# Experts stage: gates and the last up projection taken sooner; embedding: weight loads behind other patch tiles

## The diff under test

In the experts stage, the gates of the next pair are found, weighed and added up in steps 10, 11 and 12 instead of 11, 12 and 13, and TensorE turns them in step 14 instead of 15. The scaling and the split of the piece of the next layer's weights move from steps 9 and 10 to 12 and 13. The last up projection of a pair is issued ahead of the next pair's down projection of step 2 instead of behind it, and VectorE's residual in that step ahead of `weigh`.

In the embedding, the four raw weights (`a_o`, `a_v`, `a_qk`, `f_hash`, in this order) are loaded behind the patch tiles 2, 3, 5 and 8 instead of 2, 3, 4 and 5. Their seven chunks (two of `a_o`, one of `a_v`, three of `a_qk`, one of `f_hash`) are split behind the tiles 0, 1, 3, 5, 6, 7 and 8 instead of 0 to 6.

```diff
-    front = [(3, ("xT",)), (5, ("hash",)), (7, ("sim",)), (15, ("wT",))]
+    front = [(3, ("xT",)), (5, ("hash",)), (7, ("sim",)), (14, ("wT",))]
...
             def slot(p):
                 for t in range(NT):
+                    if t == LAG - 1 and not p.first:
+                        up(p.shift(-1), NT - 1)
                     down(p, t)
                     for use in banks.step(p, t):
                         shared(p, use, None if p.last else p.shift(1))
                     if t >= LAG:
                         up(p, t - LAG)
-                    elif not p.first:
+                    elif t < LAG - 1 and not p.first:
                         up(p.shift(-1), t + NT - LAG)
...
-                    if t == 10:
+                    if t == 13:
                         act.wait_ge(scale_set, p.val(1, 1))
                         split.high(act, p, late["split"], scale_now[:, 0:1])
...
-                    weigh(p, t)
                     if t == LAG - 1 and not p.first:
                         residual(p.shift(-1))
+                    weigh(p, t)
...
-                    if t == 9:
+                    if t == 12:
                         if not p.first:
                             dve.wait_ge(split.used, p.val(1, 0))
                         dve.tensor_copy(scale_now[:], cell(late["scales"], p)).then_inc(scale_set, 1)
-                    if t == 10:
+                    if t == 13:
                         dve.wait_ge(scale_set, p.val(1, 1))
                         split.low(dve, p, late["split"], scale_now[:, 0:1])
...
+                        if t == 10:
+                            find_hits(p.shift(1))
                         if t == 11:
-                            find_hits(p.shift(1))
+                            gate_hits(p.shift(1))
                         if t == 12:
-                            gate_hits(p.shift(1))
-                        if t == 13:
                             sum_hits(p.shift(1))
                             low_gates(p.shift(1))
...
+    LOADED, SPLIT = (2, 3, 5, 8), (0, 1, 3, 5, 6, 7, 8)
...
     def after(n):
-        return chunks[n:n + 1]
+        return [chunk for tile, chunk in zip(SPLIT, chunks) if tile == n]
...
             for n in range(2, NT):
                 patch(n)
-                if n - 2 < len(weights):
-                    src, raw, _, raw_in = weights[n - 2]
+                if n in LOADED:
+                    src, raw, _, raw_in = weights[LOADED.index(n)]
                     sp.dma_start(raw[:], src).then_inc(raw_in, 16)
```

## The program it belongs to

```python
# embedding: 36 patches of 768 values per image -> 256; then a class row and 77 word rows: 114 rows per image
proj = jnp.einsum('bnk,dk->bnd', patches, W) + b
out = jnp.concatenate([cls, proj], axis=1) + pos_embedding
...
# experts (first layer's FFN): 64 experts of width 32, 4 chosen per row
h = jnp.einsum('btd,pd->btp', x, hasher_w)
sim = jnp.einsum('btp,np->btn', h, keys)
vals, idx = jax.lax.top_k(sim, TOP_K)
w = jax.nn.softmax(vals, axis=-1)
for k in range(TOP_K):
    proj = jax.nn.silu(jnp.einsum('btd,btdp->btp', x, values_down[idx[..., k]]))
    out = out + jnp.einsum('btp,btpd->btd', proj, values_up[idx[..., k]]) * w[..., k:k + 1]
return x + out * scale
```

## Baseline

| what | value |
|---|---|
| median of 2 runs | 1454.25 us (1454.18 to 1454.32) |
| the profiled execution's own time | 1452.09 us |
| its span | 1450.1 us |
| granted TensorE clock, mean over the span | 0.974 |
| TensorE matmuls busy | 1349.7 us, 93% of the span |
| VectorE busy | 1075.8 us, 74% |
| ScalarE busy | 980.6 us, 68% |
| GpSimd busy | 471.7 us, 33% |

### Its profile

The page is one execution under the profiler, slowest core; times in us unless marked ns, Lnnn a source line. Parts: engine busy times, 40 slices in busy tenths (PEclk is TensorE's granted clock), DMA queues, the critical chain, the costliest instruction groups (busy, mean ns, idle before and its releaser), DMA issues. The chain is left out here.

```text
span 1450.1 us, 40446 instructions
## 1 busy us (share of the span) xinstructions
PE 1349.7 (93%) x14425; PEld 1159.6 (80%) x14434; DVE 1075.8 (74%) x2356; ACT 980.6 (68%) x3470; POOL 471.7 (33%) x534
## 2 busy tenths in 40 slices
PE   7799999999489999999998999999999999987887
PEld 6588888887389999999997788888888888875754
DVE  2588888887477777777774577777777777774988
ACT  2499999998347544444445587777777777782965
POOL 4255565444212121212120123222222322223955
PEclk9899999999799999999999999999999999997999
DMA  9101111000200000000000000000000000000002
GB/s 242 50 28 37 38 38 38 29 29 1 79 9 16 7 14 8 14 7 14 7 7 1 2 2 1 0 0 0 0 0 0 0 0 0 0 2 1 0 20 84
DMA packets 17997, 29.93 MB, mean 21 GB/s; under 512 B 3832, under 2 KB 8664, under 8 KB 17816
## 3 DMA queue, kind: packets, MB, share of 16 engines
q1 hardware_dynamic: 15544, 26.13, 6.1%
q0 software_dynamic: 1536, 2.53, 0.6%
q10 hardware_dynamic: 864, 0.59, 0.2%
HBM read 24.27 MB, written 3.74 MB: 19 GB/s over the span
## 5 line engine op out<-in xcount | busy, mean ns | idle before, releaser
L1219 ACT ACTIVATE f_silu<-f_psD 128x228 f32<-128x228 f32 x256 | 92.1, 360 | 176.7 <-PE f_psD L277 175.1
L720 ACT ACTIVATE a_E<-a_E,a_rmax 114x114 f32<-114x114 f32 x512 | 191.9, 382 | 22.9 <-DVE a_rmax L836 22.9
L1349 DVE TENSOR_TENSOR f_hid<-f_silu,f_psW 128x228 f32<-128x228 f32 x256 | 99.6, 389 | 85.4 <-ACT f_silu L1219 68.4
L793 POOL TENSOR_TENSOR a_E<-a_E,a_rinv 114x912 f32<-114x912 f32 x64 | 111.2, 1738 | 143.5 <-DVE a_rinv L857 143.5
L877 DVE TENSOR_TENSOR a_qkT_low<-a_psM,a_qkT_high 128x456 f16<-128x456 f32 (+1 forms) x192 | 119.4, 623 | 38.3 <-ACT a_qkT_high L683 26.6
L793 POOL TENSOR_TENSOR f_x<-f_x,a_rinv 114x912 f32<-114x912 f32 x64 | 108.7, 1709 | 118.4 <-DVE a_rinv L857 118.4
L275 PE MATMUL a_psM<-a_xT_high,a_late_high 128*128 128x228 f16 x512 | 136.1, 266 | 9.3 <-DVE a_qkT_low L877 7.3
L683 ACT ACTIVATE a_qkT_high<-a_psM 128x456 f16<-128x456 f32 (+1 forms) x160 | 87.1, 545 | 84.9 <-PE a_psM L277 78.6
L718 ACT ACTIVATE f_x<-f_x 114x114 f32<-114x114 f32 x512 | 144.0, 288 | 0.0
L275 PE MATMUL f_psU<-f_late_high,f_hid_high 128*114 128x256 bf16 x512 | 142.2, 278 | 1.0 <-DVE H L1369 0.2
L277 PE MATMUL f_psU<-f_late_high,f_hid_low 128*114 128x256 bf16 x512 | 139.8, 273 | 0.0
(11 more groups left out here) (257 smaller groups left out, 4308.3 us busy)
## 6 DMA issues: line engine op xcount, KB each, us to landing
a_next_piece<-f_late_dram SPq DMA_DIRECT2D x16, 256.0 KB, 2.7
a_after_piece<-a_late_dram SPq DMA_DIRECT2D x16, 256.0 KB, 2.9
f_next_piece<-a_late_dram SPq DMA_DIRECT2D x16, 256.0 KB, 2.7
out_dram<-H SPq DMA_DIRECT2D x32, 114.0 KB
f_x<-patches_dram SPq DMA_DIRECT2D x9, 384.0 KB, 11.9
raw_a_qk<-a_qk_dram SPq DMA_DIRECT2D x1, 1024.0 KB, 15.5
tok_W<-tok_W_dram SPq DMA_DIRECT2D x2, 384.0 KB, 4.1
f_x<-f_gate_dram SPq DMA_DIRECT2D x1, 768.0 KB, 4.6
```

The source lines that it names most:

```text
L720: m = act.activation(x, x, ACT.Exp, bias=rmax[d][0:S, n:n + 1], accum_out=total)
L793: pool.tensor_tensor(E[d][0:S], E[d][0:S], rinv[d][0:S, :].unsqueeze(2).to_broadcast([S, 8, S]), ALU.mult).then_inc(scaled, 1)
L1219: act.activation(act_s[j % 2][:].rearrange("p s k -> p (s k)"), psD[j % 2][:, 0:PAIR], ACT.Silu).then_inc(silu_done, 1)
L1349: dve.tensor_tensor(hid[j % 2][:].rearrange("p s k -> p (s k)"), act_s[k][:].rearrange("p s k -> p (s k)"), psW[k][:, 0:PAIR], ALU.mult).t ...
```

## On the chip

The edit saved 1.0% of the run time.

| | kernel before | kernel after |
|---|---|---|
| first comparison, 2 runs each, median | 1454.25 us | 1438.96 us |
| ratio, 95% interval | | 0.9895 (0.9852 to 0.9937) |
| the profiled execution's own time | 1452.09 us | 1438.99 us |
| its span | 1450.1 us | 1437.0 us |
| granted TensorE clock, mean | 0.974 | 0.977 |

A forecast was written before the change was run, and what follows sets the result against it. TensorE was taken to bound the experts stage, with VectorE and ScalarE waiting for it. 1454.25 less 7.5 us (15 seams) and 2 us (embedding) gave 1444.75, forecast as 1445 us, between 1438 and 1453.

The forecast's parts named there:

- The copy of the gates in front of a pair's first down projection: Seam between expert pairs: gates turned a step sooner give the copy a whole step to hide in, 0.2 to 0.3 us a seam.
- The earlier hits: Experts: gates ready for hits moved from 515.68 to about 514.3 us, since hits need only the indices, copied before the gates end.
- The residual in front of step 3's up projection: Experts seam: a wait of 0.28 us each should go, as the residual gets some 0.7 us more.
- the sum of 0.5 us a seam: Experts: gates' copy and residual gaps together, about 0.5 us at each of 15 seams, 7.5 us in all.
- the experts' term: Experts stage: short gaps at 15 seams between pairs go, 7.5 us gained.
- The strongest way to the other side: Experts: VectorE falls behind in steps 12 and 13, TensorE waits some 0.4 us a seam beyond what it saves; 1458 us.
- The embedding's 2 us: Embedding: the 3.52 us TensorE stall before the sixth patch tile shrinks with the 1 MB weight behind that tile; 2 us gained.
- the stop would move to the seventh patch tile: Embedding: with the 1 MB weight behind the sixth patch tile, the seventh waits behind that weight.
- VectorE and ScalarE would be kept busy with splits up to the last tile: Embedding: the chain from VectorE through ScalarE's split and back stays busy up to the last tile; 2 us gain counted overall.

## Afterwards

### Why the prediction was right, and where its steps failed

The forecast was 1445 us, 9.5 less than before, between 1438 and 1453, from short gaps at the seams between pairs of images in the experts (7.5 us) and from the embedding (2 us). The first comparison measured 1438.96 us, 15.3 less, which is inside the range, near its end; 5 more runs of the same kernel beside 9 of the kernel before had their middle at 1445.94 us, 7.8 less (ratio 0.9949, 0.9936 to 0.9963).

**The main cause** is what was forecast: TensorE bounds the experts and no longer stops for most of the short waits at the seam of two pairs. In every trace of the changed kernel, and of the one with both changes in the experts and the embedding as before, the 15 distances between the pairs' first norms took 355.0 to 355.2 us, against 361.7 and 362.1 in the two traces with the experts unchanged; and the way from the last of them to the next stage took 50.0 us against 51.1. Against the first trace of the kernel before this is 7.5 to 7.8 us together.

The stops below are those of the matmuls themselves: the distance from one start to the next less the usual 0.10 us, as means of eight pairs in the second half of the stage.

**The copy of the gates in front of a pair's first down projection** was put at 0.2 to 0.3 us a seam. The matmuls stood there for 0.27 us, and this is gone. Right. The earlier hits were ready as forecast: in the pair that was read they start 6.32 us ahead of the next pair's first down projection, one step more than the 5.00 before.

**The residual in front of step 3's up projection** was put at 0.28 us a seam, from the wait of the weight loads, and was to vanish, since it got 0.7 us more. This step failed. The matmuls stood there for only 0.22 us, and with just the up projection and the residual taken forward they did not stand there at all; but in the whole change 0.19 us remain on the mean of eight pairs, nearly all of it in four of them. With the gates out of the way TensorE comes to this point sooner (with the gates alone moved the stop is 0.50 us), and then VectorE's order of work is the limit. The timeline of the kernel after shows VectorE in such a seam, and then TensorE's up projection:

```profile
520.95 0.88 DVE L362 SCALAR_TENSOR_TENSOR f_xn<-H,f_mv,f_rstd 114x256 f32<-114x256 f32 x2 [0.59 <-POOL f_rstd L356]
521.75 0.87 DVE L1371 SCALAR_TENSOR_TENSOR H<-f_psU,f_scale,H 114x256 f32 x2
```

```profile
522.68 0.32 PE L275 MATMUL f_psU<-f_late_high,f_hid_high 128*114 128x256 bf16 x1 [0.18 <-DVE H L1371]
```

VectorE waits 0.59 us for GpSimd's root of the next pair's norm, writes the normed rows, and only then does the residual, which ends at 522.62 us; TensorE goes on at 522.68.

**Not counted** was the turn of the gates itself, at which the matmuls stood for 0.19 us a seam because VectorE had the parts of the gates ready late; 0.03 us of it are left. So the sum of 0.5 us a seam came out at 0.39 in the second half of the stage, with one gain left out and nearly as much left standing at the residual. Over 15 seams 0.39 us would be 5.9 us, not 7.5. Most of what is missing lies at the first three seams, where the same two stops were longer than the forecast had seen: at the first, TensorE waited 1.57 us for the copied gates in the kernel before; this wait is gone with the gates moved, alone or with the rest, and it stands with the up projection moved alone.

```profile
421.47 0.37 PE L275 MATMUL f_psD<-f_xT_high,f_late_high 128*128 128x228 bf16 x1 [1.57 <-ACT f_wT L1204]
```

At the second and third seam the turn stopped the matmuls for 0.68 us each and now does for 0.03 (at the third some 0.9 us come back at other places). That the experts' term met its 7.5 us is thus in part luck.

**The two parts need one another.** The gates alone gave 2.7 us of the 15 pairs' time, the up projection alone 2.9, both 6.5 to 6.7. Alone, the gates' saving is handed on: the stop at the third step's up projection grows from 0.22 to 0.50 us.

**The strongest way to the other side** was VectorE falling behind with the sum of the hits in step 12 and the split of a weight piece in step 13, for 0.4 us a seam. It did not, but it has nothing to spare: from the second seam on the turn still begins 0.15 us after VectorE's last part of the gates, as before, and the matmuls stand there for 0.02 to 0.03 us.

**The embedding's 2 us** were not kept in any timed comparison; this term of the sum failed. That the stop would move to the seventh patch tile, and that VectorE and ScalarE would be kept busy with splits up to the last tile, was right, and the second took back most of what the first gave: TensorE ends 2.4 us sooner in the first pair of traces, but VectorE turns to the last tile's rows only 0.75 us sooner, at 37.10 us instead of 37.85, since it first waits for ScalarE's half of a piece of `a_qk` and makes the other half. The kernel after:

```profile
36.49 0.69 DVE L2030 TENSOR_TENSOR a_qk_low<-raw_a_qk,a_qk_high 128x512 bf16<-128x512 f32 x1 [2.18 <-ACT a_qk_high L2003]
```

The kernel before, where only TensorE is waited for:

```profile
37.85 0.43 DVE L2022 TENSOR_TENSOR f_x<-tok_ps,tok_pos 128x256 f32<-128x256 f32 x1 [1.74 <-PE tok_ps L1983]
```

The first attention then begins 0.6 us sooner, and behind its second pair 0.2 are left. With this part alone the kernel took 1452.89 us against 1452.81, which leaves room for a gain of at most 1.0 us. With both other parts in place two traces differ by 1.9 us in its favour, the medians by 3.5 us against it, at different granted clocks; over four traces with each embedding the experts begin 1.4 us sooner on the mean with the new one, within ranges that overlap. Whether it is worth anything stays open.

**The rest of the first comparison's 15.3 us is not the change's.** Between its two traces 5.1 us of 13.1 lie at the entries into the second attention and the FFN, whose code is the same. A second trace of the same changed kernel has them back: 48.07 and 51.86 us there, against 46.29 and 48.10 in its first trace and 47.75 and 51.72 before. Further 2.2 us are the difference between the kernel before as it was timed, at 1454.25 us, and as it was traced, at 1452.09. That 1438.96 us still lies in the range, by 1 us, is luck: the range was not widened for such differences between executions.

### What to carry to other kernels

When an engine that bounds a stage stops at several places of one seam, the places can be links of one chain, as here: taking away one hands part of the gain to the next, so sum them only after asking what the engine meets next and how soon that will be ready. Take a stop from the matmuls' own starts; the waits of weight loads, which run under matmuls, only point to it. Where a change gives under 1%, cut both traces at the same instructions and believe the stretches that hold changed code; time the whole over several runs before the rest is explained.

### What the runs showed of the hardware

One program took 1438.9 to 1447.7 us over its runs, with mean granted clocks of 0.977 down to 0.970. Where one stage hands over to the next and TensorE is partly idle, the granted clock fell to 0.50, which is 1.2 GHz, at one place in one execution and not in another. Stretches of 2 us at the end of the second attention, in the first trace of the kernel after (the columns of the windows view):

```profile
1294.00:1296.00 2.00, 0.66 (x7) 0.44 (x5) 1.61 (x4) 2.00 (x8) 0.58 (x1) 1.00 0.00 0
1296.00:1298.00 2.00, 1.65 (x16) 1.69 (x16) 0.20 (x1) 0.35 (x1) 1.13 (x1) 1.00 0.00 0
1298.00:1300.00 2.00, 2.00 (x27) 1.68 (x25) 0.48 (x1) 0.00 (x0) 0.00 (x0) 1.00 0.00 0
```

and in the second trace of the same program:

```profile
1296.00:1298.00 2.00, 0.99 (x8) 0.77 (x8) 1.60 (x5) 2.00 (x10) 0.19 (x2) 1.00 0.00 0
1298.00:1300.00 2.00, 1.26 (x7) 1.29 (x8) 0.59 (x1) 0.74 (x1) 1.52 (x1) 0.72 0.00 0
1300.00:1302.00 2.00, 2.00 (x11) 2.00 (x10) 0.00 (x0) 0.00 (x0) 0.00 (x0) 0.50 0.00 0
1302.00:1304.00 2.00, 2.00 (x26) 1.74 (x24) 0.48 (x1) 0.00 (x0) 0.00 (x0) 0.93 0.00 0
...
1310.00:1312.00 2.00, 2.00 (x12) 2.00 (x11) 0.00 (x0) 0.00 (x0) 0.00 (x0) 0.50 0.00 0
```

Before it, TensorE was partly idle in both (0.66 and 0.99 us busy of 2); in the first the clock stays at full, in the second it falls to 0.50 twice in the same work. The 43 matmuls of 1296 to 1300 us there are, but for one at the edge, the 44 of 1298 to 1304 us here: 3.65 us busy against 5.26. The Trainium skill says in "TensorE: Matmul & The Clock Gate", Part 1, "What's actually happening", that the number of slow matmuls differs from run to run of one kernel, and puts the cost of the ramp to full speed at under 1% of a typical span. The traces agree that it differs: the two spans of this program, 1437.0 and 1443.1 us, are 0.4% apart, most of it at such entries. What the slow clock costs in all, no run here shows. The 6.1 us between the two spans are more than half of what this change is worth.
